# A state-space layer, once a stage of its own, as steps between the chunks of two FFNs

## The chip, the cores and the metric

One Trainium2 chip, one of its cores. The metric is device time in microseconds. Three runs of the kernel before took 1080.19, 1082.19 and 1083.45 us: the median is 1082.19. The profile is of one further execution.

## The reference, cut to what matters

The input x has 2 batches of 1024 rows of 256 values. Six layers follow each other, each on normalised rows and added to x. The change is in the first three:

```python
x = x + 0.5 * L0_ffn(layernorm(x))          # 256 -> 1024, exact Gelu, -> 256, with two biases
x = x + L0_attn(layernorm(x))               # the state-space layer, below
x = x + 0.5 * L0_ffn(layernorm(x))          # the same FFN weights again
x = x + 0.5 * L1_ffn(layernorm(x))          # 8 experts, top 2, and a shared FFN
x = x + L1_attn(layernorm(x))               # 16 heads, causal
x = x + 0.5 * L1_ffn(layernorm(x))

# L0_attn, T = 1024 rows a batch, 64 states
g       = sigmoid(gate)
x_shift = (roll(x, -512) @ W_shift.T) * g + x * (1 - g)
x_norm  = (x_shift - mean) * rsqrt(var + eps) * ln_gamma + ln_beta
k, v    = x_norm @ W_key.T, x_norm @ W_value.T
wkv     = exp(-exp(time_first) * sigmoid(k)) * v
state_t = state_{t-1} * exp(time_decay) + wkv_t          # scan over the 1024 rows
output  = state @ W_output.T
```

The roll by half of the rows exchanges the two 512-row halves of a batch, so the layer needs both halves of a batch at once.

## The kernel before, in words

The 2048 rows are four groups of 512 (`GW`), each four tiles of 128 (`GT`). A batch is two groups. Matrices that need more than f16 are held as two f16 parts, a high one (`wh`, `xTh`) and a low one (`wl`, `xTl`); a product then takes three matmuls (high by high, high by low, low by high). The FFN takes the high part of x alone and both parts of the weights, two matmuls.

The weights come in 20 chunks of 1064 columns through a ring of four stages (`stage`). ScalarE makes the high part of a chunk (`act_weights`, L729), VectorE the low part (`dve_weights`, L946); SP loads the next chunk once a stage is free.

Every layer begins with the same steps on a group: VectorE takes mean and variance (`dve_moments`, L804 to L812), GpSimd the inverse root (`pool_root`, L1120), VectorE scales (`dve_scale`, L821), ScalarE casts to f16 (`act_round`, L716), TensorE transposes (`pe_transpose_high`, L440), ScalarE copies the result out of PSUM (`act_high_out`, L720); where a low part is wanted, VectorE forms it (L831), TensorE transposes it (L449), and VectorE copies it out (L835).

One FFN chunk is one group (`pe_ffn`): for c of 0 to 7 TensorE makes a hidden tile of 128 columns (four matmuls of 512 columns, L495), ScalarE its Gelu (L735), and TensorE projects tile c - 2 (eight matmuls of 256 columns, L507). The hidden tiles turn through four PSUM banks. VectorE adds the result to x (`dve_ffn_sum`, L952 and L958).

Between the four chunks of the first FFN and the four of the second stands the layer as a loop over the two batches (`pe_wkv`, `act_wkv`, `dve_wkv`). For a batch: the shift product (L663); VectorE multiplies by g, adds x times 1 - g (prepared by `dve_skip`), takes moments, subtracts and multiplies by gamma, scales and adds beta (L1047 to L1073, all on f32); ScalarE casts, TensorE transposes high and low parts in f16 (L675), key and value products (L684); the gate is Exp, add 1, reciprocal, Exp (L783, L1090, L1092, L786); then a scan of the first 512 rows on 64 partitions, the carried state taken to the other 64 partitions by a small matmul (L694), the scan of the second 512 rows, and the output product (L702). In the gaps the next two groups are normalised and transposed.

Each engine runs its own list of instructions in the order written. The order across engines is held by semaphores that count. SP writes zeros into the token buffer (34 transfers of 512 KB, L1562) after the last weight chunk. Behind the second FFN comes the shared-expert FFN, first product at L545; nothing of it starts earlier.

Of the kernel before, what the change touches and what calls it, by code (L numbers as in the profile page):

```python
# [70 lines left out]
O_SH = O_W1 + FC * D  # L71
O_WK = O_SH + KD * D
O_WV = O_WK + KD * NST
O_WO = O_WV + KD * NST
O_RT = O_WO + D
# [9 lines left out]
WCOLS = O_AO + KD * D  # L85
WCH = 1064
RING = 4
SHARED = 49 * 1024
NCHUNK = WCOLS // WCH
NWG = NCHUNK // RING  # L90
assert WCOLS % WCH == 0 and NCHUNK % RING == 0


S_B0, S_LW, S_U, S_BQ, S_BK = 0, FC, FC + 1, FC + 2, FC + 4
SCOLS = FC + 6

R_B1, R_G, R_GAM, R_BET, R_BV, R_BO = range(6)
# [5 lines left out]
def block_kernel(nc, x_in, w_in, small_in, rows_in, ident_in, table_in, masks_in, alibi_in, out):  # L103
    ctx = ExitStack()
    with ctx:
# [48 lines left out]
        rows = sb("rows", [P, 6, D], F32)  # L154
# [8 lines left out]
        zeros = stage_raw[:, (NG - 1) * GT * D:NG * GT * D].bitcast(F16)  # L163

        sg = moe_part("sg", [P, 3, GW], F32)
# [33 lines left out]
        got = moe_part("got", [P, 2, GT, 2, D], F32)  # L199
# [8 lines left out]
        omg = wkv_part("omg", [P, D], F32)  # L208
        gsc = wkv_part("gsc", [P, D], F32)
        R = wkv_part("R", [P, 2, GT, D], F32)  # L210
        z = wkv_part("z", [P, 2, GT, D], F32)
        zh = wkv_part("zh", [P, 2, GT, D], F16)
        zl = wkv_part("zl", [P, 2, GT, D], F16)
        zTh = wkv_part("zTh", [P, 2, KD, GW], F16)
        zTl = wkv_part("zTl", [P, 2, KD, GW], F16)
        zstat = wkv_part("zstat", [P, 2, GT, 6], F32)
        zmv = wkv_part("zmv", [P, 2, GT, 2], F32)
        zve = wkv_part("zve", [P, 2, GT], F32)
        zrstd = wkv_part("zrstd", [P, 2, GT], F32)

        ka = wkv_part("ka", [P, GW], F32)
        eg = ka[:, 0:D]
        ev = wkv_part("ev", [P, GW], F32)
        kb = wkv_part("kb", [P, GW], F32)
# [4 lines left out]
        stl = wkv_part("stl", [P, GW], F16)  # L229
        decay = sb("decay", [P, 1], F32)  # L230
# [4 lines left out]
        def by_chunk(v):  # L235
# [25 lines left out]
        low_banks = [ctx.enter_context(nc.psum_tensor(f"bank{i}", [P, 512], F32)) for i in range(2)]  # L261
        mid = ctx.enter_context(nc.psum_tensor("mid", [P, 4, 512], F32))
        bank = [low_banks[0][:], low_banks[1][:]] + [mid[:, i, :] for i in range(4)]
# [5 lines left out]
        zth_bank, ztl_bank = [[bank[i].bitcast(F16).rearrange("p (k c) -> p k c", k=KD) for i in pair]  # L269
                              for pair in ((1, 2), (3, 1))]  # L270
        y_of = [ybank, mid[:, 0:2, :]]
# [6 lines left out]
        early_done = sem("early_done")  # L278
        const_done = sem("const_done")
# [3 lines left out]
        set_done = sem("set_done")  # L283
# [14 lines left out]
        xTl_done = sem("xTl_done")  # L298
        h_ready = sem("h_ready")
        gelu_done = sem("gelu_done")  # L300
        y_ready = sem("y_ready")
# [41 lines left out]
        zg_done = sem("zg_done")  # L343
        kb_done = sem("kb_done")
        wkv_done = sem("wkv_done")
        carry_ready = sem("carry_ready")
        act_set = sem("act_set")

        R_done = sem("R_done")
        sh_ready = sem("sh_ready")  # L350
        z_read = sem("z_read")
        zn_done = sem("zn_done")
        zsum_done = sem("zsum_done")
# [3 lines left out]
        zrstd_done = sem("zrstd_done")  # L357
        zh_done = sem("zh_done")
        zl_done = sem("zl_done")
        zth_ready = sem("zth_ready")  # L360
        ztl_ready = sem("ztl_ready")
# [3 lines left out]
        ek_done = sem("ek_done")  # L365
        sig_done = sem("sig_done")
        ev_done = sem("ev_done")
        st_done = sem("st_done")
        sth_done = sem("sth_done")
        stl_done = sem("stl_done")  # L370
        out_done = sem("out_done")
# [57 lines left out]
        def halves_of(n):  # L429

            if isinstance(n, int) and (12 <= n < 16 or n >= 20):
                return hl[:, n % 4, :, 0:D], hl[:, n % 4, :, D:2 * D]
            return nh[:], nl[:]
# [55 lines left out]
        def pe_ffn(pe, n, f, g, steps):  # L489
# [10 lines left out]
            def project(c):  # L500
                pe.wait_ge(gelu_done, FC * f + c + 1)
                if c == 0:
                    pe.wait_ge(x_done, n + 1)
                    pe.wait_ge(w_low, 5)
# [1595 lines left out]
```

## Time and profile before

| | |
|---|---|
| median of three runs | 1082.19 us |
| the profiled execution, its own time | 1084.34 us |
| its span | 1082.3 us |
| TensorE busy | 894.5 us, 83% |
| VectorE busy | 691.2 us, 64% |
| ScalarE busy | 519.0 us, 48% |
| mean granted TensorE clock | 0.915 |

The span runs from the first to the last instruction; the execution's own time is 2.0 us longer. PE is TensorE, DVE VectorE, ACT ScalarE, POOL GpSimd, SP the queue that issues most transfers. Starts and windows are in us from the span's start. A row of the timeline has start, duration, engine, line and operation; in square brackets stands the idle time of the engine ahead of it and what ended it. Matmuls are pipelined: the distance between starts is what one costs in a stream. The granted clock is given as a share of full speed: 1.00 is 2.4 GHz, 0.50 is 1.2 GHz.

### The profile page before, as it was taken

What the parts mean: (1) busy time and instruction counts of PE and PEld (TensorE: products, weight loads), DVE (VectorE), ACT (ScalarE), POOL (GpSimd) and SP (SyncE); (2) the same over time, 40 slices, a digit from 0 to 9 for tenths busy, and PEclk for the clock granted to TensorE, in tenths of its full rate; (3) what the DMA queues carried; (4) which work ended last, traced back from release to release, by engine and by line L of the source; (5) the groups of instructions that cost most, each with busy time, mean ns of one, the idle gap of its engine ahead of it and who ended that gap; (6) DMA issues with size and microseconds to landing.
All of it is one profiled execution on the core that took longest, in us unless ns stands there. A gap on an engine that the chain in (4) does not pass through costs nothing.

```text
span 1082.3 us, 20070 instructions
## 1 busy us (share of the span) xinstructions
PE 894.5 (83%) x6656; PEld 522.9 (48%) x6656; DVE 691.2 (64%) x1573; ACT 519.0 (48%) x987; POOL 182.9 (17%) x173
## 2 busy tenths in 40 slices
PE   3976454997888999868769999999988678899996
PEld 1654232554556776444324334443433445577753
DVE  5577979555764444885757777777762758544456
ACT  5772213454434554225136766666665435255431
POOL 1011101003540002632010000000000036200074
PEclk8998666798999999979889999999999779899998
DMA  8425910000122442314221101100100012233343
GB/s 297 137 82 235 404 40 0 1 2 33 57 73 74 128 126 78 91 39 138 87 73 27 24 17 32 32 16 16 32 2 1 1 40 74 79 122 122 100 118 122
DMA packets 55914, 85.78 MB, mean 79 GB/s; under 512 B 7704, under 2 KB 44696, under 8 KB 55832
## 3 DMA queue, kind: packets, MB, share of 16 engines
q1 hardware_dynamic: 47296, 65.87, 18.8%
q0 software_dynamic: 6144, 16.79, 5.0%
q10 hardware_dynamic: 2400, 2.14, 0.6%
q8 instruction: 46, 0.75, 0.3%
q14 instruction: 28, 0.23, 0.1%
HBM read 39.88 MB, written 45.35 MB: 79 GB/s over the span
## 4 chain that ended last, share of the span: by engine, by line
PE 45%; issue 28%; DVE 11%; ACT 5%; POOL 5%; DMA 4%; SPq 1%; POOLq 0%; DVEq 0%; ACTq 0%
PE mid L599 7%; PE bank L1349 7%; PE ybank L1372 6%; PE mid L1305 5%; PE ybank L621 5%; PE mid L545 4%; ACT shared L1364 3%; POOL shared L1137 3%; PE bank L589 3%; PE ybank L562 2%; PE mid L610 2%; DVE x L1015 2%; POOL scratch_tokens L1129 1%; DMA shared<-scratch_operands 1%; DMA xTl<-scratch_operands 1%
## 5 line engine op out<-in xcount | busy, mean ns | idle before, releaser
L1314 DVE TENSOR_REDUCE mxs<-mid 128x1 f32<-128x768 f32 (+7 forms) x256 | 188.5, 756 | 73.1 <-PE mid L1307 69.2
L1364 ACT ACTIVATE shared<-bank 128x512 f32<-128x512 f32 (+3 forms) x384 | 173.0, 489 | 93.4 <-PE bank L1354 62.5
L1137 POOL DMA_INDIRECT shared<-scratch_outputs,shared x64 | 64.1, 1002 | 220.2 <-issue 122.9
L562 PE MATMUL ybank<-wh,shared 128*128 128x256 f16 (+1 forms) x384 | 72.2, 276 | 20.3 <-DVE shared L975 14.3
L1027 DVE SCALAR_TENSOR_TENSOR shared<-mid,shared 128x176 f32<-128x176 f32 x78 | 26.7, 342 | 93.7 <-ACT shared L767 93.7
L599 PE MATMUL mid<-wh,shared 128*128 x312 | 85.5, 322 | 0.0
L1120 POOL TENSOR_TENSOR rstd<-ve,mhalf 128x4 f32<-128x4 f32 x24 | 31.7, 1319 | 294.6 <-DVE ve L812 294.5
L1372 PE MATMUL ybank<-shared,hT 128*17 128x512 f32 (+3 forms) x768 | 79.3, 491 | 0.0
L750 ACT ACTIVATE shared<-mid 128x512 f32<-128x512 f32 (+1 forms) x48 | 28.5, 595 | 101.8 <-PE mid L545 101.8
L1129 POOL DMA_INDIRECT scratch_tokens<-stage,shared x64 | 65.2, 1018 | 52.1 <-DVE shared L904 34.6
L763 ACT COPY shared<-bank 128x512 f16<-128x512 f16 x78 | 45.6, 585 | 58.0 <-PE bank L589 57.8
L545 PE MATMUL mid<-xTh,wh 128*128 128x512 f16 x176 | 67.9, 386 | 1.6 <-DVE shared L984 1.6
L1349 PE MATMUL bank<-xTh,xTl 97*128 97x512 f16 (+3 forms) x192 | 60.5, 331 | 9.8 <-ACT shared L1364 7.8
L545 PE MATMUL mid<-xTl,wh 128*128 128x512 f16 x176 | 68.0, 386 | 0.0
L507 PE MATMUL ybank<-wh,hT 128*128 128x256 f16 x256 | 62.7, 284 | 6.3 <-DVE wl L946 3.3
L545 PE MATMUL mid<-xTh,wl 128*128 128x512 f16 x176 | 67.9, 386 | 0.0
L1349 PE MATMUL bank<-shared 97*128 97x512 f16 (+3 forms) x192 | 62.2, 338 | 5.5 <-DMA shared<-hT 2.3
L984 DVE SCALAR_TENSOR_TENSOR shared<-mid,shared 128x512 f32<-128x512 f32 (+1 forms) x48 | 33.1, 691 | 52.4 <-PE mid L545 37.7
L621 PE MATMUL ybank<-wh,shared 88*128 x312 | 64.0, 273 | 0.3 <-DVE shared L1031 0.3
L507 PE MATMUL ybank<-wl,hT 128*128 128x256 f16 x256 | 62.5, 284 | 0.0
L1305 PE MATMUL mid<-shared 96*128 96x512 f16 (+1 forms) x192 | 53.4, 338 | 9.6 <-DMA shared<-scratch_operands 5.1
L735 ACT ACTIVATE hT<-mid,small 128x512 f16<-128x512 f32 x64 | 43.0, 686 | 37.8 <-PE mid L495 37.5
(262 smaller groups left out, 2016.1 us busy)
## 6 DMA issues: line engine op xcount, KB each, us to landing
scratch_tokens<-stage SPq DMA_DIRECT2D x34, 512.0 KB, 5.2
stage<-in_w SPq DMA_DIRECT2D x20, 532.0 KB, 3.7
hT<-scratch_tokens SPq DMA_DIRECT2D x78, 128.0 KB, 2.1
scratch_outputs<-hT SPq DMA_DIRECT2D x78, 128.0 KB, 2.0
scratch_operands<-shared SPq DMA_DIRECT2D x48, 128.0 KB, 1.8
shared<-scratch_operands SPq DMA_DIRECT2D x16, 208.0 KB
x<-in_x ACTq DMA_DIRECT2D x4, 512.0 KB, 12.1
out_x<-x SPq DMA_DIRECT2D x4, 512.0 KB, 3.3
```

Of the source, the lines that this page charges most:

```text
L507: last = nc.tensor.matmul(ybank[:, t // 2, (t % 2) * D:(t % 2 + 1) * D], hT[:, c, t * P:(t + 1) * P], W(ws, O_W1 + c * D, D), start=(c == ...
L545: last = nc.tensor.matmul(bk, W(ws, off + k * width, P), xs[:, k, tokens(g)], start=(k == 0 and i == 0), stop=(k == KD - 1 and i == 2))
L562: last = nc.tensor.matmul(ybank[:, t // 2, (t % 2) * D:(t % 2 + 1) * D], us[r_, q % 3, t * P:(t + 1) * P], ws[r_, O_SP + c * D:O_SP + (c + ...
L599: last = nc.tensor.matmul(mid[:, i % 2, 0:2 * FE], xT[:, i % 2, h, k, :], ws[:, bass.ds(at + (O_EX + k * 2 * FE), 2 * FE)], start=(k == 0 ...
L621: last = nc.tensor.matmul(ybank[:, i % 2, 0:D], us[0:FX, i % 2, h * P:(h + 1) * P], ws[0:FX, bass.ds(at + (O_EX + KD * 2 * FE + h * D), D) ...
L1129: nc.gpsimd.indirect_dma_start(sent_dram, bass.IndirectOffsetOnAxis(ap=sidx[:, j, g * GT + t:g * GT + t + 1], axis=0), hl[:, g, t, :], Non ...
L1137: nc.gpsimd.indirect_dma_start(got[:, g % 2, t, j, :], None, y_dram, bass.IndirectOffsetOnAxis(ap=gidx[:, j, g * GT + t:g * GT + t + 1], a ...
L1305: nc.tensor.matmul(dst[:, q, 0:w], qop[par][0:KM, qt // GT, j, (qt % GT) * P:(qt % GT + 1) * P], kop[par][0:KM, q, j, 0:w], start=True, st ...
L1314: nc.vector.tensor_reduce(mxs[:, v:v + 1], flat[:, 0:(qt + 1) * P], AX.X, ALU.max).then_inc(mx_done, 1)
L1349: last = nc.tensor.matmul(bank[e % 2][:, c0:512], kop[par][0:KM + 1, kt // GT, j, (kt % GT) * P:(kt % GT + 1) * P], qop[par][0:KM + 1, qc, ...
L1364: nc.scalar.activation(prob_t[:, s % 2, j, c0:512], bank[e % 2][:, c0:512], ACT.Exp, scale=1 / SS).then_inc(exp_done, 1)
L1372: last = nc.tensor.matmul(ybank[32 * j:32 * j + VW, 0, c0:512], vq[:, par, kt, j * VW:(j + 1) * VW], prob_t[:, s % 2, j, c0:512], start=(k ...
```

## The change

The loop over batches is gone. The layer's instructions become steps that the FFN chunks call between their products: chunks 2 and 3 (the last two of the first FFN) carry batch 0, chunks 4 and 5 (the first two of the second FFN) batch 1. For that a chunk's hidden tiles use two PSUM banks instead of four.

What is computed is moved. g is multiplied into the shift weights, gamma into the key and value weights, once, on the f32 weights in `stage` before they are split; 1 - g becomes a diagonal matrix (`dgh`, `dgl`), so x times 1 - g is six more matmuls into the same accumulation; beta times the weights is a row (`brow`) added by two matmuls of one row each. The layer's rows are transposed in f32, not as two f16 parts, and split after the transposition: ScalarE copies the high part out of PSUM, VectorE subtracts. The sigmoid becomes a Tanh with the factors in `nu`. FFN rows are written as f16 by VectorE's scale itself, without a cast by ScalarE. The zeros are written three transfers ahead of each of the later weight chunks, from a tile of their own. Rows of x are loaded by SP. The loops over chunks are written out.

```diff
-WCH = 1064
+WCH = 1071
...
         def pe_ffn(pe, f, steps):
+                if f == 0 and c % 4 == 0:
+                    pe.wait_ge(w_low, 1 + c // 4)
+                if c >= 2:
+                    pe.wait_ge(gelu_done, FC * f + c - 1)
-                        last = nc.tensor.matmul(bank[2 + c % 4], W(ws, O_W0 + k * FF + c * P, P),
+                        last = nc.tensor.matmul(bank[2 + c % 2], W(ws, O_W0 + (c * KD + k) * P, P),
...
+        def pe_ffn_turn(pe, p, dst):
+            pe.wait_ge(nf_done, p + 1)
+            if p:
+                pe.wait_ge(xTf_done, p)
...
+                    last = nc.tensor.transpose(out_[:, k, t * P:(t + 1) * P], nf[p % 2][:, t, k * P:(k + 1) * P],
+                                               ident[:])
+        def pe_wkv_turn(pe, g, src, done, ready):
+            pe.wait_ge(done[0], done[1])
+            dst = pair[g % 2]
+            for t in range(GT):
+                for k in range(KD):
+                    last = nc.tensor.transpose(dst[:, k, t * P:(t + 1) * P], src[:, g % 2, t, k * P:(k + 1) * P],
+                                               ident32[:])
+        def pe_shift(pe, b, h):
...
+            for i in range(2):
+                t = 2 * (h % 2) + i
+                dst = half_bank[h][:, i * D:(i + 1) * D]
+                for s, (xs, ws) in enumerate(((xTh, wh), (xTh, wl), (xTl, wh))):
                     for k in range(KD):
+                        nc.tensor.matmul(dst, xs[:, k, bass.ds((2 * b + 1 - j) * GW + t * P, P)],
+                                         W(ws, O_SH + k * D, D), start=(i == 0 and s == 0 and k == 0), stop=False,
+                                         skip_group_check=True)
+                for s, (xs, ws) in enumerate(((xTh, dgh), (xTh, dgl), (xTl, dgh))):
+                    for k in range(KD):
+                        last = nc.tensor.matmul(dst[:, k * P:(k + 1) * P], xs[:, k, tokens(g, t, P)], ws[:, k, :],
+                                                start=False, stop=(s == 2), skip_group_check=True)
+        def pe_kv(pe, b, j):
...
+            for i, (ws, zs) in enumerate(((wh, zTh), (wh, zTl), (wl, zTh))):
+                for k in range(KD):
+                    nc.tensor.matmul(bank[j], W(ws, O_KV + k * KVW + at, 2 * NST), zs[:, j, k, :],
+                                     start=(i == 0 and k == 0), stop=False)
+            for i in range(2):
+                last = nc.tensor.matmul(bank[j], brow[0:1, i, at:at + 2 * NST], ones_r[0:1, :], start=False,
+                                        stop=(i == 1))
...
+        def act_gates(act, b):
+            act.wait_ge(decay_done, 3)
             for j in range(2):
+                act.wait_ge(kv_ready, 2 * b + j + 1)
+                nc.scalar.activation(ka[j * NST:(j + 1) * NST, :], bank[j][NST * (1 - j):NST * (2 - j), :], ACT.Tanh,
+                                     scale=0.5 / WS).then_inc(tanh_done, 1)
+            act.wait_ge(tanh_done, 2 * b + 2)
+            nc.scalar.activation(ev[:], ka[:], ACT.Exp, bias=nu[:], scale=nu[:]).then_inc(ev_done, 1)
...
+        def dve_wkv_in_low(dve, g):
+            dve.wait_ge(xTwh_done, g + 1)
+            nc.vector.tensor_tensor(xTl[:, :, tokens(g)], pair[g % 2], xTh[:, :, tokens(g)],
+                                    ALU.subtract).then_inc(xTwl_done, 1)
...
+        def dve_scan(dve, b):
...
+                nc.vector.tensor_tensor(wkv[rows_, :], bank[j][rows_, :], ev[rows_, :], ALU.mult).then_inc(wkv_done, 1)
...
+            nc.vector.tensor_tensor_scan(st32[0:NST, :], decayw[0:NST, :], wkv[0:NST, :], 0.0, ALU.mult,
+                                         ALU.add).then_inc(st_done, 1)
+            dve_state_low(dve, b, 0)
+            dve.wait_ge(carry_ready, b + 1)
...
         SP
+            load_rows(0, x0_in_done)
+            for c in range(RING):
+                load_weights(c)
...
+            for c in range(2 * RING, NCHUNK + 1):
+                for k in range(at, min(at + 3, XROWS // ZROWS)):
+                    sp.dma_start(sent_dram[k * ZROWS:(k + 1) * ZROWS, :].rearrange("(p r) c -> p (r c)", p=P),
+                                 zeros).then_inc(zero_in, 16)
+                at += 3
+                if c < NCHUNK:
+                    load_weights(c)
...
         TensorE
+            pe_ffn_turn(pe, 0, bank[0])
+            pe_ffn(pe, 0, {3: [lambda e: pe_ffn_turn(e, 1, bank[0])], 5: [pe_bias_row], 6: [lambda e: pe_ffn_turn(e, 2, bank[0])]})
+            pe_ffn(pe, 1, {4: [lambda e: pe_ffn_turn(e, 3, bank[0])]})
+            def pe_wkv_first(b):
+                    (0, [lambda e: pe_ffn_turn(e, NG + 1, bank[4])] if b else []),
+                    (1, [lambda e: pe_wkv_in(e, q)]),
+                    (3, [lambda e: pe_wkv_in(e, q + 1)]),
+                    (5, [lambda e: pe_shift(e, b, 0), lambda e: pe_shift(e, b, 1)]),
+                    (6, [lambda e: pe_shift(e, b, 2), lambda e: pe_shift(e, b, 3)]),
+                    (7, [lambda e: pe_wkv_mid(e, b, 0)]))}
+            def pe_wkv_second(b):
+                return {0: [lambda e: pe_wkv_mid(e, b, 1), lambda e: pe_kv(e, b, 0)],
+                        1: [lambda e: pe_kv(e, b, 1)],
+                        4: [lambda e: pe_carry(e, b), lambda e: pe_wkv_out(e, b, 0)],
+                        5: [lambda e: pe_wkv_out(e, b, 1)],
+                        7: [lambda e: pe_ffn_turn(e, NG + 2 * b, bank[4])]}
+            for b in range(B):
+                pe_ffn(pe, 2 + 2 * b, pe_wkv_first(b))
+                pe_ffn(pe, 3 + 2 * b, pe_wkv_second(b))
+            pe_ffn(pe, 6, {0: [lambda e: pe_ffn_turn(e, 7, bank[4]), lambda e: pe_transpose_high(e, 0)],
+                           1: [lambda e: pe_transpose_low(e, 0, 0)],
+                           3: [lambda e: pe_router(e, 0, 0)], 5: [lambda e: pe_transpose_high(e, 1)],
+                           7: [lambda e: pe_transpose_low(e, 1, 1)]})
...
         VectorE
+            dve_ffn_sum(dve, 0)
+            dve_front_moments(dve, 3, 0)
+            dve_weights(dve, 1, 0)
+            dve_wkv_scale(dve, 3, 0)
+            dve_front_moments(dve, 4, 3)
+            dve_weights(dve, 1, 1)
+            dve_ffn_scale(dve, 4, 3)
...
+            for b in range(B):
+                dve_ffn_sum(dve, 1 + 2 * b)
+                dve_front_moments(dve, k, 2 * b + 1)
+                dve_wkv_in_low(dve, 2 * b)
+                dve_wkv_scale(dve, k, 2 * b + 1)
+                low(10 + 5 * b)
+                dve_wkv_in_low(dve, 2 * b + 1)
+                low(11 + 5 * b)
+                dve_z_moments(dve, b, 0)
...
+                dve_z_low(dve, b, 0)
+                dve_ffn_sum(dve, 2 + 2 * b)
+                dve_z_low(dve, b, 1)
...
+                dve_scan(dve, b)
+                dve_wkv_sum(dve, b, 0)
+                dve_state_low(dve, b, 1)
+                dve_front_moments(dve, 7 + 3 * b, 2 * b)
+                dve_wkv_sum(dve, b, 1)
+                dve_ffn_scale(dve, 7 + 3 * b, NG + 2 * b)
+                low(14 + 5 * b)
+                dve_front_moments(dve, 8 + 3 * b, 2 * b + 1)
...
+                dve_ffn_scale(dve, 8 + 3 * b, NG + 2 * b + 1)
```

In the second half of the loop on VectorE, `dve_front_moments(6, 2)` with a scale for the layer's batch 1 stands ahead of the first scan, and the routing's first moments and scale ahead of the second one. `low(c)` is the low half of weight chunk c. The z moments and scales go by halves of a group (256 rows), straight from PSUM.

## Rows read from the trace of the kernel before

**Rows 1.** The page: busy tenths in 40 slices, TensorE and its granted clock.
```profile
PE   3976454997888999868769999999988678899996
...
PEclk8998666798999999979889999999999779899998
```

**Rows 2.** Windows: stretch, us, busy per engine (PE to POOL), PEclk, DMA share, GB/s.
```profile
14.00:276.00 262.00, 189.93 (x1270) 122.17 (x1271) 180.28 (x424) 117.09 (x147) 35.44 (x27) 0.80 0.31 111
...
276.00:1082.00 806.00, 703.53 (x5380) 399.98 (x5378) 504.79 (x1133) 396.63 (x836) 146.09 (x140) 0.95 0.22 65
```

**Rows 3.** The same windows of chunk 1, the layer's two stretches and chunk 7.
```profile
36.50:52.10 15.60, 14.92 (x108) 9.64 (x106) 10.75 (x21) 11.96 (x16) 2.01 (x1) 1.00 0.48 140
...
92.00:148.00 56.00, 28.75 (x174) 18.59 (x175) 45.02 (x93) 11.86 (x13) 5.11 (x4) 0.66 0.83 328
148.00:199.00 51.00, 26.64 (x161) 17.01 (x160) 42.29 (x89) 11.86 (x13) 5.11 (x4) 0.63 0.00 0
...
254.30:276.30 22.00, 17.52 (x149) 11.50 (x148) 13.26 (x50) 11.22 (x14) 9.47 (x9) 0.92 0.14 48
```

**Rows 4.** Waits, 0 to 290 us: waiter <- releaser; us, count, mean us.
```profile
ACT shared L777 <- DVE shared L1073: 44.8, 4, 20.7
...
PE bank L675 <- ACT shared L777: 22.4, 2, 11.2
```

**Rows 5.** Timeline of TensorE, 64 to 130 us.
```profile
87.90 0.38 PE L495 MATMUL mid<-xTh,wl 128*128 128x512 f16 x1
88.11 0.27 PE L507 MATMUL ybank<-wh,hT 128*128 128x256 f16 x1
...
88.99 0.61 PE L440 MATMUL bank<-ident,nh 128*128 128x128 f16 x8
89.43 0.27 PE L507 MATMUL ybank<-wh,hT 128*128 128x256 f16 x1
```

**Rows 6.** Timeline of TensorE, 586.5 to 590 us: f32 transposes.
```profile
587.66 0.60 PE L1386 MATMUL ybank<-ident,t 128*128 128x128 f32 x4
```

**Rows 7.** Timeline of TensorE from the start: the first product.
```profile
14.24 0.61 PE L495 MATMUL mid<-xTh,wh 128*128 x1 [1.19 <-ACT xTh L720]
```

**Rows 8.** Timeline of VectorE, 30 to 135 us.
```profile
36.76 1.29 DVE L952 SCALAR_TENSOR_TENSOR t<-ybank,rows 128x512 f16<-128x512 f32 x2 [1.27 <-PE ybank L507]
38.04 1.29 DVE L958 SCALAR_TENSOR_TENSOR x<-t,x 128x512 f16 x2
39.25 1.40 DVE L804 BATCH_NORM_STATS2 stat<-x 128x6 f32 x4
...
41.33 1.27 DVE L946 SCALAR_TENSOR_TENSOR wl<-stage,wh 128x1064 f32 x1
...
43.50 1.38 DVE L821 TENSOR_SCALAR n<-x,mv,rstd 128x256 f32 x4 [0.90 <-POOL rstd L1120]
```

**Rows 9.** Groups by line and form, 0 to 276 us: busy, mean ns.
```profile
L729 ACT ACTIVATE wh<-stage 128x1064 f32 x12 | 13.0, 1085 | 0.6 <-DMA stage<-in_w 0.6
...
L831 DVE TENSOR_TENSOR nl<-n,nh 128x1024 f16<-128x1024 f32 x6 | 7.3, 1223 | 0.1
```

**Rows 10.** Timeline of the scan's chain, 130 to 260 us.
```profile
134.65 1.22 DVE L1098 TENSOR_TENSOR_SCAN shared<-shared 64x512 f32<-64x512 f32 x1
135.90 0.62 ACT L790 CAST shared<-shared 64x512 f16<-64x512 f32 x1 [2.33 <-DVE shared L1098]
136.02 0.34 PE L694 MATMUL bank<-shared,ident 64*64 64x1 f32 x2 [5.19 <-DVE shared L1098]
...
137.81 0.68 DVE L1107 TENSOR_TENSOR shared<-shared 64x512 f16<-64x512 f32 x1
```

**Rows 11.** Timeline of ScalarE: a table load and its Gelu.
```profile
16.08 1.28 ACT L735 ACT_TABLE_LOAD   x1
17.38 0.69 ACT L735 ACTIVATE hT<-mid,small 128x512 f16<-128x512 f32 x1
```

**Rows 12.** Timeline of SP: the zeros.
```profile
91.69 41.70 SPq L1562 DMA_DIRECT2D scratch_tokens<-stage  x34
```

More of the change, by code:

```diff
@@ L709, in pe_wkv, with pe_wkv_out @@
-            pe_transpose_low(pe, nb, q + 3)
+        def pe_wkv_out(pe, b, j):
+            q = 2 * b + j
+            pe.wait_ge(sth_done, q + 1)
+            pe.wait_ge(stl_done, q + 1)
+            dst = pair[1 - j]
+            rows_ = slice(j * NST, (j + 1) * NST)
+            for t in range(GT):
+                for i, (ss, ws) in enumerate(((sth, wh), (sth, wl), (stl, wh))):
+                    last = nc.tensor.matmul(dst[:, t // 2, (t % 2) * D:(t % 2 + 1) * D],
+                                            ss[rows_, t * P:(t + 1) * P], ws[rows_, O_WO:O_WO + D],
+                                            start=(i == 0 and t % 2 == 0), stop=(i == 2), skip_group_check=True)
+            last.then_inc(wy_ready, 1)
@@ L734, in act_ffn @@
                 act.wait_ge(h_ready, FC * f + c + 1)
[L735 removed]
+                nc.scalar.activation(hT[:, c, :], bank[2 + c % 2], ACT.Gelu, bias=small[:, S_B0 + c:S_B0 + c + 1],
                                      scale=1 / WS).then_inc(gelu_done, 1)
@@ new lines, in dve_z_scale, with dve_z_low @@
+        def dve_z_scale(dve, b, h):
+            q = 4 * b + h
+            dve.wait_ge(zrs_done, q + 1)
+            for i in range(2):
+                last = nc.vector.tensor_scalar(z[:, h // 2, 2 * (h % 2) + i, :], half_bank[h][:, i * D:(i + 1) * D],
+                                               zmv[:, h, i, 0:1], zrs[:, h, i:i + 1], ALU.subtract, ALU.mult)
+            last.then_inc(zn_done, 1)
+        def dve_z_low(dve, b, j):
+            dve.wait_ge(zTh_done, 2 * b + j + 1)
+            nc.vector.tensor_tensor(zTl[:, j, :, :], pair[j], zTh[:, j, :, :], ALU.subtract).then_inc(zTl_done, 1)
@@ new lines, in dve_state_low, with dve_wkv_sum @@
+        def dve_state_low(dve, b, j):
+            rows_ = slice(j * NST, (j + 1) * NST)
+            dve.wait_ge(sth_done, 2 * b + j + 1)
+            nc.vector.scalar_tensor_tensor(stl[rows_, :], st32[rows_, :], 1 / WS, sth[rows_, :], ALU.mult,
+                                           ALU.subtract).then_inc(stl_done, 1)
+        def dve_wkv_sum(dve, b, j):
+            g = 2 * b + j
+            dve.wait_ge(wy_ready, g + 1)
+            y = pair[1 - j]
+            for h in range(2):
+                xs = x[:, tiles(g, 2 * h, 2), :]
+                last = nc.vector.scalar_tensor_tensor(xs, y[:, h, :].rearrange("p (t d) -> p t d", t=2), 1 / WS, xs,
+                                                      ALU.mult, ALU.add)
+            last.then_inc(wx_done, 1)
+            dve.wait_ge(wx_done, g + 1)
```

880 lines of the change are left out of this document (432 added, 448 removed).

## The prediction

> **What bounds the kernel now.** I read the 40 slices first. TensorE's busy digits and its granted clock dip together in the first quarter of the span, and worst in slices 4 to 7 [rows 1]; so I cut the span at 276 us, where the first FFN pair and the state-space layer end and the shared-expert FFN begins. Ahead of that point TensorE is busy 190 of 262 us at a granted clock of 0.80; behind it 704 of 806 us at 0.95 [rows 2]. The change edits only what lies ahead (the code behind it gets new counter values), so the question is how long the front lasts.
>
> The stage windows say where the front loses time [rows 3]. A plain FFN chunk takes 15.6 us with TensorE busy for 14.9 of them, clock 1.00. The two stretches of the state-space layer take 56 and 51 us; TensorE is busy for half of each, its clock is 0.66 and 0.63, and no FFN runs beside them. The longest waits name the chain: TensorE's transposes wait for ScalarE's cast, 22.4 us, and that cast for VectorE's last normalising step, 44.8 us [rows 4]. So in 107 of 276 us VectorE's chain decides (45.0 and 42.3 us busy), with TensorE behind it. The last FFN chunk, with routing steps between its products, takes 22.0 us, 17.5 of them busy [rows 3]: steps put between an FFN's products are not free either.
>
> **The change part by part.** The 107 us of the layer as a stage of its own go. Its work stands between the products of chunks 2 to 5: chunks 2 and 3 carry batch 0, chunks 4 and 5 batch 1. I add up the new front on TensorE, which issues in order, and then its stalls.
>
> *FFN work.* Eight chunks at 15.6 us [rows 3] are 125. Two hidden banks instead of four move the wait for a Gelu from a chunk's projection to the next hidden product, for the same Gelu; I cost that at nothing, since ScalarE is then one product later (0.9 us) only if it is late anyway; an upper bound is 0.9 us in each chunk, 7 in all.
>
> *The layer's products.* At full clock four 512-column products start within 0.21 us of each other, eight 256-column ones take 0.88, so 0.11 each, and eight f16 transposes of 128 columns 0.44, so 0.055 each [rows 5]; four f32 transposes take 0.60, so 0.15 each [rows 6]. A batch has 32 f32 transposes (rows in and z, 4.8), 48 shift products of 256 columns (5.3), 48 of 128 columns with the diagonal that now carries 1-g (2.6), 16 of 512 columns for key and value with the bias row (3.4) and 24 of 256 columns out (2.6): 18.7, 37 for both. Routers, ranks and the three pairs of transposes for the routing stay in chunks 6 and 7: six times 0.44 and 48 small products at the 0.055 of the nearest row, 2.6 and 2.6, with the bias row's two small products some 6. The diagonal's price is a bound from transposes; taken as 256 columns it is 2.6 more a batch.
>
> *The start.* The first FFN product starts at 14.2 us [rows 7] and chunk 0 ends at 36.5 [rows 3], 6.7 us more than a plain chunk. Now x's first rows head the queue and the ScalarE queue issues three transfers fewer; against that stand three small activations with an Exp table of their own before the first copy. I take a start at 12 and the same 7 us more.
>
> *Stalls.* I walk VectorE's order with the durations of [rows 8]: FFN sum 2.5, moments 2.1, a weight's low half 1.3, the wait for GpSimd's root 0.9, scale 1.3.
> - Chunk 1 places the transposes of chunk 3's rows after its hidden product 4, which TensorE reaches 5 hidden and 3 projections (6.9 us) after chunk 0. VectorE first does sum, moments, weight, root, scale (for the layer), moments, weight, root, scale: 13.8 us. TensorE stands 6.9 us, and I add 2 for a lower clock behind it: 9.
> - Chunks 2 and 4: the second set of the layer's rows needs sum, moments, one low half (1.22, [rows 9]) and scale, 7.3 us, against 5.7: 1.6 each. Chunk 4 also wants the second turn of rows after its first product; VectorE still has weight, moments, root, scale (5.7) against 3.1: 2.6.
> - Chunks 3 and 5: the gates are two Tanh halves (nearest row 0.62, [rows 10]), an Exp, and a table load of 1.28 on either side [rows 11], with Gelu waiting behind them on ScalarE: 4.5 us against four products, 3.4: 1. Then the scan 1.22, the carry 0.34, ScalarE's cast 0.62 and the low half 0.68 [rows 10] stand right ahead of the output products; the end of the scan to the first product is 1.3, and 0.4 more for the second half. Together 2.7 each.
> - Chunk 6: 2.7 for the last turn, 1.3 for the two transposes behind it; chunk 7, where the low halves now come ahead of the routing probabilities, 1.1; another 1 for the clock.
> Sum: 9 + 3.2 + 2.6 + 5.4 + 4.0 + 1.1 + 1 = 26; with a table load more in the chain if Tanh has a table of its own, 27.
>
> *Costed at nothing.* The weights' casts are 20 as before, but spread over six chunks: 1.09 on ScalarE [rows 9] beside a Gelu of 0.69 [rows 11] fit one product pair of 1.73. The zeros took 41.7 us for 34 transfers beside the layer [rows 12]; three of them (3.7 us) now precede each weight chunk on SP's queue, while chunks are wanted some 7 us apart. Without that cover each late chunk costs TensorE up to 3.7 us at a Gelu. The gate's, gamma's and beta's setup (reciprocal of 256 included) lies in chunk 0 before VectorE's first sum. VectorE's whole front work, even unreduced, is 180 us [rows 2] from about 18 us on, 198: less than the sum below, so its order costs and not its amount.
>
> The front: 12 + 7 + 125 + 37 + 6 + 27 = 214 us against 276: 62 less. Profiled execution: 1084.3 (span 1082.3) becomes 1022. It stands 2.15 above the median of the runs shown, so 1020.
>
> *A rule weighed.* Each Gelu followed its table load within 0.02 us in this trace, and the load itself took 1.28 [rows 11]. By the Trainium skill (ScalarE: Activation LUTs, What ACT_TABLE_LOAD costs) every switch also pays a drain of some 1.38 us. With nine loads in the front the sum would be up to 12 us later; the trace does not show the drain, and the row decides.
>
> **The rivals.**
> - *All stalls covered.* If VectorE's order fits better than my walk (roots of 1.0 instead of 1.9, shorter low halves), only products are left: 187, time 993. For it: the plain chunk's 14.9 of 15.6 us. Against it: chunk 1's wait is a chain of nine steps that nothing shortens.
> - *Each step late.* If every placed step waits as in the routing chunk of before, 22.0 against 15.6 with about 2.5 us of work added, 4 us a wait pair, and the four carrying chunks meet three such pairs instead of one, 36 us are added: front 250, time 1056. For it: VectorE waits on ScalarE and GpSimd within one chunk, and a wait on TensorE holds back the FFN products behind it. Against it: half of these operands are made a chunk ahead.
> - *Slower: the clock stays low.* The granted clock was 0.66 and 0.63 where TensorE was half idle [rows 3]. The place is chunks 1 to 7: with many short waits the clock would not come back between them. The products, 168 us at full clock, take 168/c; with start and stalls (46) the front passes 276 once c is under 0.73. At 0.65 it is 304: time 1110. Against it: the last chunk with four routing steps kept 0.92 [rows 1, 3].
>
> [...]
> - *No gain.* The later stage might give it back by waiting for something of the front that is not earlier (the zeros, the last weights). Both end near two thirds of the new front: time within 3 us of before.
>
> **How the numbers follow.** Forecast 1020 (its own range 1005 to 1038): 0.60. Covered, 993: 0.17. Each step late, 1056: 0.17. Slower, 1110: 0.04. No gain: 0.02. Two in ten may lie outside: half of the covered case below 995 and half of the late one above 1046. Bounds of the unknown prices (diagonal, hidden banks, drain) move the forecast by at most 5 + 7 + 12, inside that. What a measurement here can tell from no change is about 0.3%, 3 us. Faster 0.94, same 0.02, slower 0.04.
>
> **What would show it.** The first shared-expert product near 214 us instead of 276, and 806 us behind it. TensorE idle some 7 us in chunk 1 with VectorE's scale as releaser; waits of 1 to 3 us at the second rows in, at the carry and at the turns of chunks 4 and 6. Granted clock above 0.85 over the front. Two table loads around each Exp of the gates. Wrong would be: a front whose idle time is spread evenly, a clock under 0.75, ScalarE waiting on weight transfers, or a longer stretch behind the front.

## The result and the profile after

Four runs of the changed kernel took 1007.44 to 1016.96 us, median 1009.56, against 1082.18 for the kernel before: ratio 0.934, 95% interval 0.929 to 0.939. The forecast was 1020 (995 to 1046). The profiled execution is the longest of the four: 1016.96 us, span 1015.2.

The page of the changed kernel, its 40 slices for TensorE and its granted clock, stands against [rows 1]:

```profile
PE   4799898888899997677799999999987778899995
PEclk9999998999999998699799999999989789899998
```

The dip in slices 4 to 7 (counted from 0) is gone, in the clock as in the digits. Of what is left, slices 15 to 19 lie behind the front, that is behind the first FFN pair with the layer. The windows (columns as in [rows 2]) are cut near the start of the shared-expert FFN's first product, which is at 204.5 us where it was 276.2. Then come chunks 1 to 7, each from its first product to the next chunk's:

```profile
14.00:204.00 190.00, 166.89 (x1272) 112.93 (x1271) 145.92 (x384) 100.59 (x129) 32.46 (x30) 0.96 0.40 152
204.00:1015.00 811.00, 709.03 (x5382) 401.77 (x5380) 503.59 (x1133) 397.08 (x836) 145.59 (x140) 0.94 0.21 64
33.80:57.60 23.80, 17.14 (x106) 10.68 (x104) 15.98 (x37) 11.18 (x14) 3.92 (x2) 0.86 0.71 263
57.60:83.80 26.20, 24.66 (x218) 19.40 (x217) 21.04 (x52) 11.29 (x14) 3.79 (x5) 1.00 1.02 408
83.80:108.60 24.80, 22.62 (x157) 13.98 (x155) 22.20 (x48) 15.10 (x19) 2.97 (x2) 1.00 0.48 176
108.60:137.60 29.00, 25.22 (x226) 19.70 (x224) 22.40 (x61) 12.21 (x15) 4.80 (x6) 1.00 0.21 73
137.60:162.30 24.70, 22.72 (x156) 13.95 (x155) 22.03 (x48) 16.03 (x20) 2.97 (x2) 1.00 0.00 1
162.30:186.00 23.70, 19.75 (x163) 13.61 (x162) 15.81 (x56) 11.85 (x15) 2.92 (x2) 0.86 0.01 1
186.00:204.50 18.50, 16.15 (x151) 10.86 (x149) 13.23 (x50) 11.22 (x14) 9.08 (x9) 1.00 0.16 58
```

The first two windows answer to [rows 2]: the front is 71.7 us shorter, and TensorE's clock in it is 0.96 instead of 0.80. Its busy time fell from 190 to 167 us with as many matmuls (1272 against 1270). Chunks 2 to 5, which carry the layer, run at clock 1.00 with TensorE busy for 22.6 to 25.2 of 24.7 to 29.0 us; the layer's own stretches had 0.66 and 0.63 and TensorE busy for half [rows 3]. The clock is low only in chunks 1 and 6, each behind a long wait.

TensorE's waits in the timeline behind the start, only rows with one of at least 1.2 us (idle time and its releaser in brackets):

```profile
47.81 1.04 PE L517 MATMUL low<-ident,nl 128*128 128x128 f16 x8 [6.60 <-DVE nl L1023]
...
65.42 1.06 PE L706 MATMUL mid<-ident,shared 128*128 128x128 f32 x8 [1.54 <-DVE shared L1023]
...
95.14 0.39 PE L532 MATMUL mid<-xTh,wh 128*128 128x512 f16 x1 [1.23 <-ACT hT L806]
...
112.00 0.62 PE L517 MATMUL mid<-ident,nl 128*128 128x128 f16 x8 [2.38 <-DVE nl L1023]
119.23 1.06 PE L706 MATMUL mid<-ident,shared 128*128 128x128 f32 x8 [1.40 <-DVE shared L1023]
...
148.95 0.39 PE L532 MATMUL mid<-xTh,wh 128*128 128x512 f16 x1 [1.23 <-ACT hT L806]
...
166.84 1.04 PE L517 MATMUL mid<-ident,nl 128*128 128x128 f16 x8 [3.49 <-DVE nl L1023]
...
191.07 0.19 PE L480 MATMUL low<-wh,xTh 128*128 128x9 f16 x2 [1.24 <-DVE shared L953]
```

In order: the turn (the eight transposes) of the rows for chunk 3, the layer's second rows, the Gelu behind the gate's Exp, the turn in chunk 4, the second batch's rows, its Gelu, the turn in chunk 6, and the router. The waits of 22 and 45 us of [rows 4] have no counterpart. Those two are sums over both batches, and the last number of each row is the longest single wait, not the mean: 11.2 us on TensorE before, where the longest behind the start is now 6.6.

Behind the front the profiled execution took 810.7 us against 806.1. That is within the scatter: the profile of a second set of runs (a0_after below) has 201.3 us ahead and 804.3 behind, and the thirteen profiles of this study have 804 to 817 us there.

### The profile page after: what moved, and what is told of

Read it like the earlier page. It is cut to its first block, busy times and chain, and to the rows that moved or that the text cites. A ratio compares the mean times of both kernels' runs of the same rounds, so it can differ in the third digit from the quotient of the medians.

```text
span 1015.2 us, 19612 instructions
## 1 busy us (share of the span) xinstructions
PE 877.4 (86%) x6660; PEld 515.7 (51%) x6660; DVE 657.1 (65%) x1533; ACT 503.2 (50%) x972; POOL 181.8 (18%) x178
## 4 chain that ended last, share of the span: by engine, by line
PE 57%; DVE 18%; ACT 7%; POOL 6%; issue 6%; DMA 5%; SPq 1%; DVEq 0%; POOLq 0%; ACTq 0%
PE mid L640 7%; PE low L1419 7%; PE ybank L1442 6%; PE mid L1375 5%; PE ybank L662 5%; PE mid L586 4%; POOL shared L1207 3%; ACT shared L1434 3%; PE low L630 3%; PE ybank L548 2%; PE mid L532 2%; PE ybank L603 2%; PE mid L651 2%; DVE x L1162 2%; POOL scratch_tokens L1199 2%
## 5 line engine op out<-in xcount | busy, mean ns | idle before, releaser
L1434 ACT ACTIVATE shared<-low 128x512 f32<-128x512 f32 (+3 forms) x384 | 173.4, 489 | 94.2 <-PE low L1424 62.4
L603 PE MATMUL ybank<-wh,shared 128*128 128x256 f16 (+1 forms) x384 | 73.7, 280 | 19.6 <-DVE shared L1122 13.7
L834 ACT COPY shared<-low 128x512 f16<-128x512 f16 x78 | 45.6, 585 | 58.0 <-PE low L630 57.6
L1419 PE MATMUL low<-xTh,xTl 97*128 97x512 f16 (+3 forms) x192 | 62.0, 340 | 8.9 <-ACT shared L1434 6.9
L1419 PE MATMUL low<-shared 97*128 97x512 f16 (+3 forms) x192 | 62.8, 342 | 5.5 <-DMA shared<-hT 2.2
L548 PE MATMUL ybank<-wh,hT 128*128 128x256 f16 x256 | 60.3, 277 | 0.1
L548 PE MATMUL ybank<-wl,hT 128*128 128x256 f16 x256 | 60.3, 277 | 0.0
L1375 PE MATMUL mid<-xTl,xTh 96*128 96x512 f16 (+1 forms) x192 | 53.8, 335 | 5.7 <-DMA xTl<-scratch_operands 5.7
```

The costliest lines, as they stand in the source:

```text
L548: last = nc.tensor.matmul(ybank[:, t // 2, (t % 2) * D:(t % 2 + 1) * D], hT[:, c, t * P:(t + 1) * P], W(ws, O_W1 + c * D, D), start=(c == ...
L603: last = nc.tensor.matmul(ybank[:, t // 2, (t % 2) * D:(t % 2 + 1) * D], us[r_, q % 3, t * P:(t + 1) * P], ws[r_, O_SP + c * D:O_SP + (c + ...
L1375: nc.tensor.matmul(dst[:, q, 0:w], qop[par][0:KM, qt // GT, j, (qt % GT) * P:(qt % GT + 1) * P], kop[par][0:KM, q, j, 0:w], start=True, st ...
L1419: last = nc.tensor.matmul(bank[e % 2][:, c0:512], kop[par][0:KM + 1, kt // GT, j, (kt % GT) * P:(kt % GT + 1) * P], qop[par][0:KM + 1, qc, ...
L1434: nc.scalar.activation(prob_t[:, s % 2, j, c0:512], bank[e % 2][:, c0:512], ACT.Exp, scale=1 / SS).then_inc(exp_done, 1)
```

## The experiments

The front's end is the start of the shared-expert FFN's first product in the run's one profile; median and ratio are over all its runs. The kernel before ends its front at 276.2. Where runs were not taken beside each other, their ratios are compared, not their medians. A front's end is from one execution, and two profiles of the unchanged kernel differ there by 3.2 us (1.7 in chunk 0, 0.9 each in chunks 1 and 6), so small differences of a front count for little by themselves.

| run | what differs | front's end, us | median, us | ratio to before, 95% |
|---|---|---|---|---|
| a0_after | the changed kernel again | 201.3 | 1013.3 | 0.937 (0.934 to 0.939) |
| e2_bunched | steps not spread | 250.1 | 1057.2 | 0.977 (0.974 to 0.979) |
| e7_vector_work | VectorE's work put back | 221.9 | 1031.3 | 0.951 (0.948 to 0.954) |
| e3_exp_gate | Tanh undone | 216.2 | 1022.7 | 0.944 (0.941 to 0.948) |
| c1_all_undone | these three together | 284.8 | 1098.1 | 1.011 (1.007 to 1.014) |
| e6_before_two_banks | kernel before, two banks | 269.5 | 1080.3 | 0.998 (0.996 to 0.999) |
| e1_rows3 | chunk 3's rows early | 200.0 | 1009.5 | 0.930 (0.928 to 0.933) |
| b0_zeros_last | zeros behind the weights | 201.9 | 1012.5 | 0.934 (0.930 to 0.937) |
| b1_rows3_zeros | both | 195.7 | 1006.3 | 0.928 (0.926 to 0.931) |
| b2_rows3_zeros_turns | and two turns later | 195.0 | 1006.9 | 0.927 (0.924 to 0.930) |
| b3_order | and VectorE reordered | 189.3 | 998.1 | 0.922 (0.920 to 0.925) |

**The changed kernel again.** 

> The changed kernel once more, as the measure for the runs beside it: 1005 to 1013 us. Its first four runs lay between 1007.4 and 1017.0; if the profile taken first is again the longest of its runs, the 4.6 us that the part behind the front gained in the first profile (810.7 against 806.1 us) belongs to that one execution; if all runs show it, the change has lengthened the later stages.

It took 1013.3 us (1007.5 to 1016.9), and its profile, the shortest of its runs, has 804.3 us behind the front. So the longer part behind the front was scatter between executions; two of these runs took as long as the first profiled one (1016.8 and 1016.9).

**The cover taken away.**

```diff
-                    (1, [lambda e: pe_wkv_in(e, q)]),
-                    (3, [lambda e: pe_wkv_in(e, q + 1)]),
-                    (5, [lambda e: pe_shift(e, b, 0), lambda e: pe_shift(e, b, 1)]),
-                    (6, [lambda e: pe_shift(e, b, 2), lambda e: pe_shift(e, b, 3)]),
-                    (7, [lambda e: pe_wkv_mid(e, b, 0)]))}
+                    (7, [lambda e: pe_wkv_in(e, q), lambda e: pe_wkv_in(e, q + 1),
+                         lambda e: pe_shift(e, b, 0), lambda e: pe_shift(e, b, 1),
+                         lambda e: pe_shift(e, b, 2), lambda e: pe_shift(e, b, 3),
+                         lambda e: pe_wkv_mid(e, b, 0)]))}
```

(The second chunk's steps and ScalarE's likewise.) 

> The layer's steps are no longer spread between a chunk's products: TensorE and ScalarE do all of a chunk's steps at its eighth hidden tile. All products, the folded weights and the single Tanh stay. Theory (the gain is the cover that FFN products give to the layer's chain): by the durations in the changed kernel's trace, bare chain against products, chunks 2 and 4 lose 5 us each and chunks 3 and 5 some 14 each, more with a lower clock in the waits: 38 to 56 us in all, 1048 to 1066. Rival (the gain is the smaller work: g, gamma and beta folded, no cast, one Tanh): the chain bare costs little more than covered, under 15 us, at most 1025.

It costs 44 us by the medians and 49 by the fronts, as the theory said. The windows of its front, and of its chunks 2 and 3:

```profile
14.00:250.00 236.00, 178.01 (x1275) 118.42 (x1274) 145.74 (x384) 101.08 (x129) 32.46 (x30) 0.88 0.33 123
...
55.40:89.60 34.20, 27.32 (x218) 20.43 (x217) 18.73 (x48) 11.49 (x14) 3.18 (x5) 0.90 0.91 344
89.60:132.00 42.40, 27.08 (x157) 16.37 (x156) 24.94 (x57) 15.09 (x19) 4.36 (x4) 0.80 0.28 96
```

VectorE does the same 145.7 us of work as in the changed kernel (145.9); chunk 2 is 8.0 us longer and chunk 3 17.6, and the clock in them falls to 0.90 and 0.80. So taking the cover away takes back nearly two thirds of the gain (48.8 of 74.9 us in the front).

**VectorE's work put back.**

```diff
         def dve_z_scale(dve, b, h):
+            for i in range(4):
+                more = nc.vector.tensor_tensor(extra[:, i, :], half_bank[h], decayw[:], ALU.mult)
```

> VectorE gets back about as much work as the folding took from it (the products with g and 1 - g, two additions): four operations of 128x512 a half group, results unused, 2.7 us ahead of each z scale, 22 us in all. Theory (between the shift products and the key products VectorE's chain is the last to arrive, with under 2 us of slack): 8 to 10 us a batch come onto the path, 16 to 20 in all, 1025 to 1030. Rival (once the layer is covered, VectorE has time to spare in the front, 151 us busy of 196, and the folding is worth nothing by itself): under 5 us.

It costs 18 us by the medians, as the theory said (the time, 1031.3, lies just above its 1030). TensorE now waits for the z scales, 1.8 and 5.4 us a batch:

```profile
82.78 1.09 PE L708 MATMUL low<-ident,shared 128*128 128x128 f32 x8 [1.79 <-DVE shared L1068]
91.91 1.97 PE L708 MATMUL mid<-ident,shared 128*128 128x128 f32 x8 [5.43 <-DVE shared L1068]
```

Behind the second wait the transposes run at the lower level (1.97 against 1.09 us for eight). The second batch has the same two waits (1.81 and 5.45). Once covered, the layer still has VectorE's chain on the path there, so less work on it is needed too.

**The Tanh undone.**

```diff
-                nc.scalar.activation(ka[j * NST:(j + 1) * NST, :], bank[j][NST * (1 - j):NST * (2 - j), :], ACT.Tanh,
-                                     scale=0.5 / WS).then_inc(tanh_done, 1)
+                nc.scalar.activation(ka[j * NST:(j + 1) * NST, :], bank[j][NST * (1 - j):NST * (2 - j), :], ACT.Exp,
+                                     scale=-1.0 / WS).then_inc(tanh_done, 1)
...
+            nc.vector.tensor_scalar(ka[:], ka[:], 1.0, None, ALU.add).then_inc(sig_done, 1)
+            dve.wait_ge(sig_done, 2 * b + 1)
+            nc.vector.reciprocal(ka[:], ka[:]).then_inc(sig_done, 1)
```

> The single Tanh undone: the gate is again Exp, add 1, reciprocal, Exp, with the two VectorE operations ahead of the scan (0.4 and 3.4 us in the trace of the kernel before). Theory (the scan's chain is the path in chunks 3 and 5, and ScalarE's second Exp holds the next Gelu): 5 to 6 us a batch, 10 to 12 in all, ratio 0.945 to 0.948. Rival (the four products between the keys and the carry cover it): under 3 us in all, ratio at most 0.939.

The ratio is 0.944 against 0.934 to 0.937 for the unchanged kernel, some 8 to 11 us: the theory, a little under its 0.945. By the fronts it is 14.9. The place is the one expected, a Gelu behind the second Exp, where the wait was 1.23:

```profile
98.39 0.61 PE L533 MATMUL mid<-xTh,wh 128*128 128x512 f16 x1 [6.38 <-ACT hT L807]
...
157.92 0.61 PE L533 MATMUL mid<-xTh,wh 128*128 128x512 f16 x1 [6.18 <-ACT hT L807]
```

**All three.** 

> Three of the earlier runs' edits in one kernel: the layer's steps bunched at the eighth hidden tile, VectorE's extra work ahead of each z scale, and the gate as Exp, add 1, reciprocal, Exp. Singly they cost 44, 18 and 9 us against the unchanged kernel in the same calls. Theory (the three are separate terms of the gain: cover, VectorE's work, the gate): they add up, 71 us, so the kernel is about as slow as the one before, 1080 to 1088, ratio 0.997 to 1.004. Rival (they overlap: where the chain is bare, VectorE's work lies beside the shift products and the gate's Gelu is not waiting): under 60 us, at most 1072, ratio 0.990.

It took 1098.1 us, above what both said. The sum itself is borne out by the fronts: 48.8 + 20.6 + 14.9 = 84.3 us singly against 83.5 together (each less 201.3). By the ratios the singles cost 43, 16 and 8 us, 67 together, and the three at once 80; the scatter behind the front goes into these, so I go by the fronts for the sum, with their 3 us. The sign holds either way: without cover, folding and Tanh the changed kernel is slower than the one before, by 8.6 us in the front. Which part of what is left costs that was not tried.

**One part alone on the kernel before.**

```diff
+                if c >= 2:
+                    pe.wait_ge(gelu_done, FC * f + c - 1)
-                        last = nc.tensor.matmul(bank[2 + c % 4], W(ws, O_W0 + k * FF + c * P, P),
+                        last = nc.tensor.matmul(bank[2 + c % 2], W(ws, O_W0 + k * FF + c * P, P),
```

> The kernel before with one part of the change alone: each FFN chunk's hidden tiles turn through two PSUM banks instead of four, so that a hidden product waits for the Gelu two tiles back. Theory (the same Gelu is waited for one product later, and ScalarE is ahead): no difference, 1081 to 1085 us. Rival (ScalarE's casts and table loads between Gelus then reach TensorE): up to 0.9 us in each of eight chunks, 7 us, about 1089.

In the kernel before two banks cost nothing; the ratio is even 0.0025 under 1 (0.0009 to 0.0042). In its profile the waits for a Gelu moved one product forward, and the front's last two chunks are 2.8 and 1.4 us shorter. Why was not tried, nor whether four banks would shorten a Gelu wait in the changed kernel, where casts and table loads stand between the Gelus (waits of 1.23 us twice, 1.11 and 0.46).

**Chunk 3's rows early.**

```diff
+            dve_front_moments(dve, 3, 3)
+            dve_ffn_scale(dve, 3, 3)
             dve.wait_ge(const_done, 3 * 16)
             dve_ffn_sum(dve, 0)
-            dve_front_moments(dve, 3, 0)
+            dve_front_moments(dve, 4, 0)
...
-            dve_front_moments(dve, 4, 3)
             dve_weights(dve, 1, 1)
-            dve_ffn_scale(dve, 4, 3)
```

> VectorE normalises chunk 3's FFN rows before it sums chunk 0, in the 4.4 us in which it waits for chunk 0's last products, instead of behind the layer's first rows. Theory (TensorE's wait in chunk 1 is VectorE's order and nothing else): the 6.6 us wait ahead of the transposes goes, and with it the products at half clock behind it (some 2.4 us); the front ends 9 us earlier, the time is 9 us under the unchanged kernel's, and TensorE arrives at the transposes near 41 us without a wait. Rival (the wait only moves, because VectorE's low halves or the weight transfers, which share the queue with the zeros, are the next to be late): chunk 2 loses part of it again, 3 to 5 us gained.

The wait of 6.6 us went, as the theory said (one of 1.92 for VectorE's sum came up), and chunk 1 shrank from 22.9 (a0_after) to 16.5 us; but chunk 2 grew from 26.2 to 30.6. Its chain, one row of ScalarE, VectorE and TensorE each:

```profile
51.16 1.09 ACT L795 ACTIVATE wh<-stage 128x1071 f16<-128x1071 f32 x1 [4.27 <-DMA stage<-in_w]
...
52.29 1.27 DVE L1002 SCALAR_TENSOR_TENSOR wl<-stage,wh 128x1071 f16<-128x1071 f32 x1 [4.94 <-ACT wh L795]
...
56.11 0.37 PE L548 MATMUL ybank<-wh,hT 128*128 128x256 f16 x1 [2.19 <-DVE x L1111]
```

ScalarE waits for a weight chunk, VectorE for ScalarE, and TensorE for the sum that stands behind that on VectorE. The weight chunk stood behind zeros in SP's queue. The rival was right: 3.9 us gained by the medians, 1.3 by the fronts.

**Zeros behind the weights,** alone and with the early rows.

```diff
-            for c in range(2 * RING, NCHUNK + 1):
-                for k in range(at, min(at + 3, XROWS // ZROWS)):
...
-                if c < NCHUNK:
-                    load_weights(c)
+            for c in range(2 * RING, NCHUNK):
+                load_weights(c)
+            for k in range(XROWS // ZROWS):
...
```

> The changed kernel with all 34 zero transfers behind the last weight chunk, nothing else changed. In the run with the early rows ScalarE waited 4.3 us for a weight chunk that stood behind zeros, and that wait took back 4.4 of the 6.4 us gained. Theory (the zeros ahead of the weights cost nothing as long as TensorE's wait in chunk 1 covers them): the same time as the unchanged kernel within its scatter, 1008 to 1014, ratio to the kernel before 0.934 to 0.938. Rival (weights behind zeros hold up the front in this kernel too): 3 to 5 us less, ratio near 0.932. Second rival (the later zeros come too late for the expert stage's first scatter): slower.

> Early rows for chunk 3 and the zeros behind the weights, together. Theory (the early rows alone lost their gain to the weight transfers): the wait of ScalarE for the weight chunk and the 4 us of TensorE's in chunk 2 go; the front ends 9 to 10 us earlier than in the unchanged kernel, near 192 to 195 us; ratio 0.926 to 0.928. Rival (VectorE's sum of chunk 1 is late for another reason, its four low halves): the front stays at 200 us, ratio 0.930.

Alone: ratio 0.934, front 201.9, no difference. With the early rows the wait for the weight chunk falls from 4.27 to 0.35 us, and the front ends at 195.7:

```profile
47.60 1.10 ACT L795 ACTIVATE wh<-stage 128x1071 f16<-128x1071 f32 x1 [0.35 <-DMA stage<-in_w]
```

The zeros ahead of the weights cost 0 or 4 us of the front, depending on whether a longer wait covers them. The time alone does not show the 4: the intervals of e1_rows3 and b1_rows3_zeros overlap.

**Turns later, and VectorE's order.**

```diff
-            pe_ffn(pe, 6, {0: [lambda e: pe_ffn_turn(e, 7, bank[4]), lambda e: pe_transpose_high(e, 0)],
+            pe_ffn(pe, 6, {0: [lambda e: pe_transpose_high(e, 0)],
...
+                           2: [lambda e: pe_ffn_turn(e, 7, bank[4])],
```

(Chunk 4's turn and ScalarE's copies likewise.) 

> As the run before it, and the transposes of the second rows in chunks 4 and 6 stand two hidden tiles later (behind product 2 instead of 0), on TensorE and ScalarE. Theory (the 2.4 and 3.5 us that TensorE stood ahead of them were only their place): both waits go, with the half clock behind the second one: 6 to 8 us less than the run beside it, ratio 0.919 to 0.921. Rival (VectorE, which makes those rows, is what bounds chunks 4 and 6): the waits come back at the next step that wants VectorE (the layer's second rows in chunk 4, the router in chunk 6): under 2 us.

```diff
                 if b:
                     dve_low(dve, 0, 0)
+                dve_ffn_sum(dve, 3 + 2 * b)
                 dve_ffn_scale(dve, 8 + 3 * b, NG + 2 * b + 1)
```

(Chunk 5's sum leaves its old place; the moments of the early rows move in chunk 0.) 

> As the run with early rows, late zeros and later transposes, and VectorE's order is changed in three places: chunk 3's and chunk 5's sums stand ahead of the scale whose rows are now wanted later, and the moments of the early rows stand ahead of the weight scaling, so that GpSimd's root is there in time. VectorE does the same work. Theory (at the heads of chunks 1, 4 and 6 VectorE's order is late, not its amount): the waits of 1.9, 2.3 and 2.7 us for its sums go, the front ends near 188 us, ratio 0.920 to 0.922. Rival (VectorE has no spare time there, as the run with its work put back suggests): the waits move on to the layer's second rows and the router, front over 193 us, ratio within 0.003 of the run before (0.927).

The later turns alone did nothing that can be told from scatter: the waits came back at the next step that wants VectorE, as the rival said, though that step was the sums (first two rows, b2; the kernel with VectorE reordered below):

```profile
106.14 0.27 PE L548 MATMUL ybank<-wh,hT 128*128 128x256 f16 x1 [2.27 <-DVE x L1111]
...
160.98 0.27 PE L548 MATMUL ybank<-wh,hT 128*128 128x256 f16 x1 [2.73 <-DVE x L1111]
```

```profile
108.14 1.07 PE L706 MATMUL mid<-ident,shared 128*128 128x128 f32 x8 [2.36 <-DVE shared L1023]
...
155.88 0.27 PE L548 MATMUL ybank<-wh,hT 128*128 128x256 f16 x1 [0.38 <-DVE x L1111]
157.09 0.62 PE L517 MATMUL mid<-ident,nl 128*128 128x128 f16 x8 [0.17 <-DVE nl L1023]
```

Against b2 the front is 5.7 us shorter. Chunk 6 has 3.0 of it: with the sum ahead of the scale its wait for the sum is 0.38 us instead of 2.73 and its granted clock 1.00 instead of 0.92. Chunk 1 has 1.3: behind the earlier moments its wait for the sum is 0.62 us instead of 1.91. Chunk 4 has 1.3 too, but there the wait only moved, from the sum (2.27) to the layer's second rows (2.36); what differs is the granted clock, 1.00 instead of 0.94, which was not tried by itself. VectorE's work is the same (145.3 us in the front, 145.8 in b2), so in chunks 1 and 6 it was the order and not the amount. This kernel is the fastest of the study: 998.1 us, ratio 0.922 (0.920 to 0.925), an interval clear of the changed kernel's (0.934 to 0.939 in a0_after); b2's (0.924 to 0.930) just touches it. The clock in its front:

```profile
14.00:189.00 175.00, 160.70 (x1274) 109.70 (x1273) 145.31 (x384) 100.88 (x129) 31.95 (x30) 1.00 0.44 165
```

## Why the prediction held, and the term that was off

The front was forecast at 214 us; it is 204.5 in the first profile and 201.3 in the second. Term by term, in the first profile (products priced by the distance between starts; a chunk's stalls are what its window then leaves):

| term | forecast, us | measured, us |
|---|---|---|
| start and chunk 0's surplus | 12 + 7 | 13.5 + 6.4 |
| eight FFN chunks, five turns of rows included | 125 | 113.6 |
| the layer's products | 37 | 36.0 |
| chunk 1's stall with its clock | 9 | 9.5 |
| chunks 2 and 4 | 1.6 and 4.2 | 1.7 and 4.1 |
| chunks 3 and 5 | 2.7 each | 2.9 and 2.8 |
| routing steps, stalls and clock of chunks 6 and 7 | 12.1 | 13.9 |

- **FFN work: the term that was mis-sized.** I took a chunk of 15.6 us as pure work. In the changed kernel's trace a hidden tile costs 0.86 us (four products, starts 0.215 apart) and a projection 0.87: eight pairs are 13.9 us. Five turns at 0.44 add 2.2. The 15.6 held the chunk's own turn and 1.2 us of waits with the idle time around them, though the waits were to be counted among the stalls. That is 11 us, and more than the whole miss of 9.5. Eight f32 transposes, a hidden tile and a projection, by their starts:

```profile
59.37 1.04 PE L706 MATMUL low<-ident,shared 128*128 128x128 f32 x8
60.24 0.38 PE L532 MATMUL mid<-xTh,wh 128*128 128x512 f16 x1
...
61.11 0.27 PE L548 MATMUL ybank<-wh,hT 128*128 128x256 f16 x1
...
61.98 0.38 PE L532 MATMUL mid<-xTh,wh 128*128 128x512 f16 x1
```

- **Layer's products.** Measured per batch: 32 f32 transposes 3.5 (0.87 for eight, four times), shift with the diagonal 7.9, keys and values 3.8, output 2.8: 18.0 against 18.7. The diagonal at the price of transposes was right; f32 transposes are 0.109 each, not 0.15.
- **Stalls.** VectorE's order, walked with durations of before, gave what a chunk loses within 0.5 us in chunks 1 to 5; chunks 6 and 7 lost 1.8 more. Chunk 1's wait was 6.60 against 6.9, with the releaser named; the second rows 1.54 and 1.40 against 1.6. Some single waits were off, so part of the agreement is luck: the output products waited 0.60 and 0.39 us for the scan's chain, not 1.3; the last turn 3.49, not 2.7; nothing waited at the transposes behind it (1.3); a Gelu wait of 1.11 in chunk 7 was not forecast. Three small sums of the walk are 0.1 to 0.2 us high (13.7, 7.1 and 5.6 by their own terms), and a cast with a Gelu, 1.78, does not quite fit the pair of 1.73; none matters here.
- **The gates.** There was a table load on either side of the Exp and none for the Tanh, so the one load more that makes 27 of 26 did not arise:

```profile
90.37 0.59 ACT L857 ACTIVATE shared<-low 64x512 f32<-64x512 f32 x1 [0.52 <-PE low L753]
90.98 1.28 ACT L860 ACT_TABLE_LOAD   x1
92.27 0.81 ACT L860 ACTIVATE shared<-shared,nu 128x512 f32<-128x512 f32 x1
93.11 1.28 ACT L806 ACT_TABLE_LOAD   x1
94.40 1.26 ACT L806 ACTIVATE hT<-mid,small 128x512 f16<-128x512 f32 x2
```

  The load starts 0.02 us behind the Tanh and the Exp 0.01 behind the load. A drain of some 1.38 us at each switch, as the Trainium skill (ScalarE: Activation LUTs, What ACT_TABLE_LOAD costs) has it, does not show here. That each Gelu of before followed its load within 0.02 us holds for four of its seven loads; behind the other three ScalarE waited for TensorE (0.70 to 4.21 us), so they neither show nor exclude a drain.
- **Costed at nothing.** Two hidden banks: confirmed on the kernel before only. Zeros: nothing in this kernel, about 4 us once chunk 1's wait is gone, near the price named for lost cover (up to 3.7).
- **Rivals.** Each step late (1056) is not what the change does; that bunching the steps gives 1057 is a coincidence of numbers, since there the chain lies bare. Its 36 us do not follow from its terms either: two more pairs of 4 us in four chunks are 32. The clock rival failed: 0.96 in the front. All stalls covered (front 187, time 993) lies near where the reordered kernel ends, 189.3 and 998, but not for its reason: that kernel still waits 13 us in chunks 1 to 7, and the 187 held the 11 us too many of FFN work. What it does show is that the order I took as given was not the best. Against this rival I had written that nothing shortens chunk 1's chain; it could be moved, since chunk 3's rows don't depend on chunk 0.
- **Time against front.** The front fell by 71.7 us, the medians by 72.6.

## What to carry to other kernels

Put a latency chain between the products of another stage and walk the in-order engines' queues with durations from the old trace: a chunk's stalls came out to half a us here, single waits to about one. Take the price of a product from the distance between starts, not from a window, which holds waits that the walk counts again. A wait hides others behind it: after removing one, look at the queues it covered (here weights behind zeros) and at the order on the engine that it waited for, before moving the waiting step.

## What the runs showed of the hardware

- Tanh ran right behind a Gelu without a table load (88.54 to 90.37 us); the Exp behind it had one of 1.28 us on either side.
- Eight f32 transposes of 128x128 took 0.87 us in a stream, eight f16 ones 0.44.
- Behind the wait of 6.6 us the granted clock was 0.50 (the lower level, 47.8 to 52.8 us): the 512-column products started 0.43 us apart for 4 us, then 0.215. Behind the same wait of 3.49 us in chunk 6 the eight transposes took 1.04 us in one profile and 0.62 in the next:

```profile
164.49 0.62 PE L517 MATMUL mid<-ident,nl 128*128 128x128 f16 x8 [3.49 <-DVE nl L1023]
```

- With nothing changed there, the part behind the front took 804 to 817 us from profile to profile, with a granted clock of 0.94 to 0.96. The front's end of one kernel lay 3.2 us apart in two profiles. A gain of a few us in the front is seen in the front's end sooner than in the time.
